# The last stage of a graph network: GpSimd adds four of the eight sets of segments into an accumulator of its own, and the last group has five sets on TensorE

**Profiler page.** One profiled execution on the slowest core, in us unless ns is written; L12 is line 12 of the kernel. 1 busy time (PEld: TensorE's weight loads), 2 busy tenths in 40 slices (PEclk: granted clock), 3 DMA queues, 4 the chain that ended last, 5 costly groups with the idle time before them and its releaser, 6 DMA issues.

```text
span 843.5 us, 10707 instructions
## 1 busy us (share of the span) xinstructions
PE 779.4 (92%) x3028; PEld 507.7 (60%) x3028; DVE 601.8 (71%) x1569; ACT 219.9 (26%) x458; POOL 127.5 (15%) x150
## 2 busy tenths in 40 slices
PE   6898898898888999999999999789999999999968
PEld 2556365364465765666667564466686585685753
DVE  8876575765767534544453563699999999999995
ACT  7632123122220311311311311502503404305200
POOL 5000000000011000000000001631351261341000
PEclk9899899999999999999999999999999999999989
DMA  5912314224131333423333100661632443330000
GB/s 165 347 63 100 113 52 159 86 76 162 62 126 70 122 109 119 162 99 137 119 112 113 63 1 16 194 214 51 187 113 79 133 138 101 103 97 0 1 1 25
DMA packets 39335, 88.39 MB, mean 105 GB/s; under 512 B 3986, under 2 KB 4319, under 8 KB 39295
## 3 DMA queue, kind: packets, MB, share of 16 engines
q1 hardware_dynamic: 34656, 72.72, 25.4%
q0 software_dynamic: 4640, 15.21, 6.1%
HBM read 86.86 MB, written 1.05 MB: 104 GB/s over the span
## 4 chain that ended last, share of the span: by engine, by line
PE 70%; DVE 14%; issue 11%; DVEq 3%; POOL 1%; ACT 1%; ACTq 0%; POOLq 0%
PE PS L762 41%; PE PS L1071 15%; PE PS L1057 11%; DVE big L1521 2%; DVE h L1148 1%; DVE tail L1512 1%; PE PS L922 1%; PE PS L771 1%; DVE x L1584 1%; DVEq L1484 1%; DVEq L1488 1%; PE PS L967 1%; PE PS L871 1%; PE PS L797 1%; DVE xn L1361 1%
## 5 line engine op out<-in xcount | busy, mean ns | idle before, releaser
L762 PE MATMUL PS<-big 128*128 128x512 f32 (+1 forms) x368 | 137.5, 524 | 1.9 <-DVE big L1412 1.7
L1512 DVE SCALAR_TENSOR_TENSOR tail<-big,coef 128x448 f32 (+3 forms) x208 | 125.1, 614 | 4.8 <-issue 4.5
L1521 DVE TENSOR_TENSOR big<-big,tail 128x448 f32 (+3 forms) x208 | 115.3, 554 | 3.6 <-DVE tail L1512 2.5
L762 PEld LDWEIGHTS PS<-big 128*128 128x128 f32 x368 | 67.4, 190 | 64.1 <-issue 54.8
L762 PE MATMUL PS<-hT,big 128*128 128x256 f32 (+1 forms) x512 | 87.0, 329 | 4.4 <-ACT hT L685 4.4
L583 POOL DMA_INDIRECT big<-h_rows,src_i x58 | 75.7, 1304 | 83.4 <-PE PS L1057 60.8
L762 PEld LDWEIGHTS PS<-hT,big 128*128 128x128 f32 x512 | 77.5, 191 | 15.2 <-ACT hT L685 7.3
L553 POOL TENSOR_TENSOR rstd<-var,minus_half 128x1 f32<-128x1 f32 x34 | 20.5, 605 | 417.3 <-DVE var L1122 417.2
L1057 PE MATMUL PS<-big,hotd_more 128*128 128x512 f32 x152 | 66.0, 592 | 0.0
L1071 PE MATMUL PS<-hotd_more,tail 128*128 128x256 f32 x280 | 63.1, 379 | 0.0
L1071 PE MATMUL PS<-hotd_more,prods 128*128 128x256 f32 x260 | 58.6, 379 | 0.0
(11 more groups left out here) (208 smaller groups left out, 1063.7 us busy)
## 6 DMA issues: line engine op xcount, KB each, us to landing
big<-in_edge_attr_dram SPq DMA_DIRECT2D x32, 512.0 KB, 3.7
big<-in_L_gnn_vn_W_dram SPq DMA_DIRECT2D x12, 1024.0 KB, 5.3
big<-in_L_gnn_m_w_dram SPq DMA_DIRECT2D x8, 1024.0 KB, 5.4
big<-in_L_gnn_gcn_W_dram SPq DMA_DIRECT2D x7, 1024.0 KB, 5.3
big<-in_L_gnn_wv_dram SPq DMA_DIRECT2D x4, 1024.0 KB, 5.3
big<-in_L_gnn_wq_dram SPq DMA_DIRECT2D x4, 1024.0 KB, 5.4
big<-in_L_gnn_wk_dram SPq DMA_DIRECT2D x4, 1024.0 KB, 5.5
big<-in_L_gnn_wo_dram SPq DMA_DIRECT2D x4, 1024.0 KB, 5.3
```

What stands on the lines that cost most here:

```text
L762: return pe.matmul(o, lhsT, rhs, start=start, stop=stop)
L1512: dve.scalar_tensor_tensor(out=prod[:, slot, tiles, :], in0=xs[:, tiles, bass.ds(i1, EXT)], scalar=coef[:, row:row + 1], in1=xe[:, tiles, ...
L1521: dve.tensor_tensor(o, o, prod[:, slot, tiles, :], ALU.add)._wait_ge(path_step, max(product_at[slot], added_at[0])).then_inc(path_step, 1)
```

**Timings so far.**

| | before |
|---|---|
| time, median of 3 runs (lowest, highest) | 847.8 us (846.3, 848.04) |
| profiled execution: its own time, its span | 845.63 us, 843.5 us |
| busy share of the span: PE, DVE, ACT, POOL | 92%, 71%, 26%, 15% |
| chain that ended last: PE, DVE, issue | 70%, 14%, 11% |

**Computes.**

```python
    def _L3_gnn_ref(x_nodes, x_edges, path_coeffs, src, dst, path_indices):
        N_SEG, EXTENT, N_PATHS = 16, 32, 64
        x1 = x_nodes[src].reshape(-1, N_SEG, EXTENT)
        x2 = x_edges.reshape(-1, N_SEG, EXTENT)
        i1, i2, i3 = (path_indices[:, 0], path_indices[:, 1], path_indices[:, 2])
        contrib = path_coeffs[None, :, None] * x1[:, i1, :] * x2[:, i2, :]
        edge_out = jnp.zeros((x2.shape[0], N_SEG, EXTENT), x_nodes.dtype).at[:, i3, :].add(contrib)
        out = jnp.zeros((n_nodes, OP_SIZE), x_nodes.dtype).at[dst].add(edge_out.reshape(-1, OP_SIZE))
        return out
...
    h = jnp.maximum(_layernorm(x, axis=-1), 0.0)
    x = x + _L3_gnn_ref(h, edge_attr_512, L3_gnn_path_coeffs, src, dst, L3_gnn_path_indices)
    return x
```

**Change tried.** The last group gets five sets (3 to 7) in place of four, in the block order 3, 0, 4, 1, 5, 6, 7, 2, so VectorE sums 44 rows there and not 48. When sets 0, 2, 3 and 1 have been transposed into PSUM, ScalarE copies them to SBUF, and GpSimd, which has cleared `h`, adds their 16 pieces of 128x64 into `h`, one after the other. VectorE adds only sets 4 to 7 (16 pieces) into x, then `h` into x for each node tile, then the node sums as before. The transposes of sets 4 and 5 are placed one each behind the sums of a set.

```diff
--- before.py
+++ after.py
@@ -36,8 +36,8 @@
 BLOCK_ROWS = 8
 SETS = PATHS // BLOCK_ROWS
 ORDER = [[0, 1, 2, 3, 4, 5, 6, 7], [1, 2, 0, 3, 4, 5, 6, 7], [2, 0, 3, 1, 4, 5, 6, 7], [2, 0, 3, 1, 4, 5, 6, 7],
-         [4, 0, 5, 1, 6, 2, 7, 3]]
-SETS_OF = [8, 7, 6, 6, 4]
+         [3, 0, 4, 1, 5, 6, 7, 2]]
+SETS_OF = [8, 7, 6, 6, 5]
 SUMMED_OF = [PATHS - 4 * n for n in SETS_OF]
 SPLIT_ROWS, SPLIT_TILE = 12, SIZES[-1] // 2
 assert SETS_OF[0] == SETS
@@ -51,6 +51,7 @@
 SUM_AT = [2, 1, 4, 2, 1]
 SUMS_AT = 3
 ZERO_CUT = 7
+BY_POOL = 4
 HOT = 8
 LINKS = 28
 FILL_L1_IN, FILL_L3 = (11, 3), 8
@@ -201,6 +202,8 @@
             return hotd_xn[:, j, :] if j < 4 else hotd_more[:, j - 4, :]
 
         setcoef = sb("setcoef", [P, SETS])
+        turned_sums = part[SUMS_AT].rearrange("p j d -> p (j d)")[:, SETS * N:(SETS + BY_POOL) * N].rearrange(
+            "p (s t c) -> p s t c", s=BY_POOL, t=NT)
         set_sums = part[SUMS_AT].rearrange("p j d -> p (j d)")[:, 0:SETS * N].rearrange("p (s n) -> p s n", s=SETS)
 
         dst_i = region(2)[:, 0:ET].bitcast(I32)
@@ -325,6 +328,7 @@
 
         h_ready, hot_squared, hotd_ready, acc_zero, path_step, tile_summed, final = map(
             sem, ["h_ready", "hot_squared", "hotd_ready", "acc_zero", "path_step", "tile_summed", "final"])
+        spare_zero, placed, turned_kept = sem("spare_zero"), sem("placed"), sem("turned_kept")
         node_summed = sem("node_summed")
         set_ready, set_used, setcoef_set, sums_out, sums_turned = map(
             sem, ["set_ready", "set_used", "setcoef_set", "sums_out", "sums_turned"])
@@ -601,6 +605,21 @@
 
                     pool.wait_ge(tile_summed, START[g])
                     fetch_sources(g + 1)
+            pool.memset(h[:], 0.0).then_inc(spare_zero, 1)
+            pool.wait_ge(spare_zero, 1)
+            places = [pool.alloc_register(f"place{i}") for i in range(4 * BY_POOL)]
+            pool.wait_ge(setcoef_set, 1)
+            pool.load(places, set_path[0:1, 0:4 * BY_POOL])
+            for at in range(BY_POOL):
+                k = OUT_ORDER[at]
+                pool.wait_ge(turned_kept, at + 1)
+                for q in range(4):
+                    n = 4 * at + q
+                    if n:
+                        pool.wait_ge(placed, n)
+                    where = pool.snap(places[4 * k + q], min_val=0, max_val=(SEGS - 1) * EXT)
+                    o = h[:, :, bass.ds(where, EXT)]
+                    pool.tensor_tensor(o, o, turned_sums[:, at, :, q * EXT:(q + 1) * EXT], ALU.add).then_inc(placed, 1)
 
 
         @block.scalar
@@ -754,6 +773,11 @@
             for k in OUT_ORDER:
                 act.wait_ge(set_used, SET_AT[GROUPS - 1] + max(0, k - (SETS - SETS_OF[-1]) + 1))
                 act.activation(set_sums[:, k, :], set_bank(k), ACT.Copy, scale=setcoef[:, k:k + 1]).then_inc(sums_out, 1)
+                if k == 5:
+                    for at in range(BY_POOL):
+                        act.wait_ge(sums_turned, (2, 2, 4, 4)[at])
+                        act.activation(turned_sums[:, at, :, :], set_bank(OUT_ORDER[at]).rearrange("p (t c) -> p t c", t=NT),
+                                       ACT.Copy).then_inc(turned_kept, 1)
 
 
         @block.tensor
@@ -1088,7 +1112,7 @@
                 for i in range(SETS_OF[g]):
                     sum_set(g, i)
                     if g == GROUPS - 1 and i:
-                        turn_sums((0, 2, 4)[i - 1], (2, 4, 6)[i - 1])
+                        turn_sums((0, 2, 4, 5)[i - 1], (2, 4, 5, 6)[i - 1])
             turn_sums(6, 7)
             sum_tiles(GROUPS - 1, 0, SPLIT_TILE, STEP_AT[GROUPS - 1] + 2 * SUMMED_OF[-1])
             turn_sums(7, 8)
@@ -1574,14 +1598,20 @@
                 while waiting:
                     add_product(*waiting.pop(0))
                 assert step[0] == STEP_AT[g + 1]
-            set_regs = [r for some in regs for r in some][0:4 * SETS]
-            dve.load(set_regs, set_path[:])
-            for at, k in enumerate(OUT_ORDER):
-                dve.wait_ge(sums_turned, max(at + 1, (2, 2, 4, 4)[at] if at < 4 else 0))
+            set_regs = [r for some in regs for r in some][0:4 * (SETS - BY_POOL)]
+            dve.load(set_regs, set_path[0:1, 4 * BY_POOL:4 * SETS])
+            for at in range(BY_POOL, SETS):
+                k = OUT_ORDER[at]
+                dve.wait_ge(sums_turned, at + 1)
                 turned = set_bank(k).rearrange("p (t c) -> p t c", t=NT)
                 for q in range(4):
-                    o = x[:, :, bass.ds(bounded(set_regs[4 * k + q]), EXT)]
+                    where = set_regs[4 * (k - BY_POOL) + q]
+                    o = x[:, :, bass.ds(bounded(where), EXT)]
                     link(dve.tensor_tensor(o, o, turned[:, :, q * EXT:(q + 1) * EXT], ALU.add))
+            dve.wait_ge(placed, 4 * BY_POOL)
+            for t in range(NT):
+                ins = dve.tensor_tensor(x[:, t, :], x[:, t, :], h[:, t, :], ALU.add)
+            link(ins)
             for t in range(NT):
                 dve.wait_ge(node_summed, t + 1)
                 dve.tensor_tensor(x[:, t, :], PS[:, t, :], x[:, t, :], ALU.add).then_inc(final, 1)
```

**Effect.** Run time stayed within half a per cent, down by 0.42%.

| | before | after |
|---|---|---|
| time, median of 5 runs each (lowest, highest) | 846.9 us (843.59, 848.04) | 842.64 us (842.38, 843.87) |
| ratio of the times, 95% interval | | 0.9958 (0.9940 to 0.9976) |
| profiled execution: its own time, its span | 845.63 us, 843.5 us | 842.64 us, 840.6 us |

The kernel became faster by 0.42%, which is 3.6 us of 846.9, with an interval of 2.0 to 5.1 us; the two medians lie 4.3 us apart. The forecast was 2.4 us less, from 847.8 to 845.4 us, in a range of 843.8 to 847.2; the measured 842.64 us lies under the range.

The account below looks back on a forecast made before the run. VectorE was to set the last group's pace, TensorE's tail following, with two nearly equal bounds at the end. The last addition at 838.5 instead of 840.91 us gave -2.4 us, so 847.8 became 845.4 us, range 843.8 to 847.2.

Parts of the forecast that it names:

- what sets the end: Last group: two nearly equal bounds, TensorE's sums ending at 840.06 us and VectorE's 32 additions at 839.58 us.
- TensorE's tail: TensorE's sums at the end of the last group, released by VectorE's first half: 21.1 us, ending near 837.8 us.
- halving the additions alone: End of the last group: halving VectorE's additions without the fifth set would win only about 0.2 us.
- the price of the fifth set: Last group: four rows less (4.2 us), four products more (1.96 us); first half ends about 2.2 us earlier, near 816.7 us.
- strongest way to the other side: Last group: GpSimd's additions hold VectorE up during the first half; 4.5 us lost would make it 849.9 us.
- the step from the stage to the time: Whole kernel: the last group's gain of 2.4 us taken off 847.8 us gives 845.4 us.

**Why the kernel became faster, and where the prediction missed.**

**The main cause is the fifth set on TensorE, not the additions on GpSimd.** The last stage, from the last group's first set products to VectorE's last addition, shrank from 78.1 to 76.2 us with the whole change. With the fifth set alone (its block order and transposes with it), and VectorE adding all 32 pieces at the end, it took 75.7 us and the kernel ran at 0.9959 of the time before (0.9947 to 0.9972). With GpSimd's additions alone it took 79.6 us and the kernel ran at 1.0018 (1.0004 to 1.0031).

**Right: what sets the end.** The prediction said that VectorE's first half releases TensorE's tail of about 21 us, that both engines' ends lie close together, and that halving the additions alone wins nearly nothing. From the start of TensorE's first-half sums to the last addition it took 21.94 us before, 21.95 us with five sets alone, and 21.81 us with the change. So 16 pieces less on VectorE are worth 0.13 us; 0.2 us were forecast. One thing was closer than the prediction has it: in the kernel before, TensorE was ready only 0.17 us ahead of VectorE's release. In a second profiled execution of that kernel TensorE shows no wait there, and the stage took the same 78.1 us.

**Right: the price of the fifth set.** Four rows less and four products more were to end the first half 2.2 us earlier. With five sets alone TensorE's sums began 2.45 us earlier in the stage. TensorE was to fit 5.4 us more into its idle 6.16 us and be ready 0.4 us ahead of VectorE; it was ready 0.8 us ahead with five sets alone and 1.4 us in the changed kernel, and its wait for set 7 was gone.

**Wrong: GpSimd's additions as free beside VectorE.** The prediction put this only into its strongest way to the other side, with 4.5 us lost, and put it at nothing in the sum, with no row for it. It cost 0.6 us: in the changed kernel the sums began 54.34 us into the stage, and 53.72 us with five sets alone. The half-width products took 0.47 us beside GpSimd's additions and 0.41 us without them. When the additions were held back to the second half, the slow products went there too (mean 467 ns against 421 in the first half) and the stage fell by 0.61 us, to 75.5 us. With this term the stage's sum comes out: 2.4 us forecast, 0.62 lost to GpSimd, 0.25 more from the fifth set and 0.07 less at the end give the measured 1.96 us. The Trainium skill, "SBUF — State Buffer", section "Who interferes with whom", says that a VectorE instruction with two SBUF inputs contends with a GpSimd instruction that reads SBUF. The half-width products agree with it; the half-width additions, which also read two SBUF inputs, stayed at 0.35 us. By the section "Summary: rules for kernel authors" of the same page of the Trainium skill the second to issue blocks fully until the first ends. Here the measurement decides otherwise: all of GpSimd's additions but the first were recorded at 0.35 to 0.49 us in the changed kernel, and a half-width product beside them lost 0.06 us.

**Wrong: the step from the stage to the time.** The prediction took 2.4 us off 847.8 us, the median of three runs, and its range went 1.6 us below the sum. This is the step that put the measured 842.64 us outside the range: it lies 2.8 us under the sum, although the stage gave less than was forecast, 1.96 us. The level it started from was not firm. With two runs more the same kernel's median was 846.9 us, and twelve later runs went from 843.54 to 849.97 us. The page before had a sign of it: the profiled execution, from which the sum's rows were read, took 845.63 us, less than the lowest of the three runs (846.3 us), and 2.4 us off that is 843.2 us, already under the range. In six profiled executions of five kernels the start of the last group lay between 761.98 and 765.69 us; the unchanged kernel's stage repeated to 0.02 us, and from the end of VectorE's first group to the start of its last, all six agree to 0.05 us (179.48 to 179.53 us). So the stage was known to a fraction of a microsecond, and the first 586 us, which come before everything that the change edits, moved by 3.7 us. The range had to hold that and did not.

**What stays open.** The ratio says 3.6 us less, with 2.0 to 5.1 us as its interval; the stage and the store behind it account for 2.1 us, inside the interval at its lower end. The fifth set alone measured 3.5 us where its stage gives 2.4, and although its stage is 0.48 us shorter than that of the whole change, its time is no shorter. That more than the spread of the executions stands behind the last microsecond is neither shown nor ruled out by these runs, and what makes the first 586 us vary stays open.

**What to carry to other kernels.**

When two engines end at nearly the same time, look for the event that releases both; a piece of work moved off one of them wins only the small gap, while an earlier release moves both. Work that is moved to GpSimd is not free beside VectorE: put it into a stretch where VectorE does not release another engine, which here took 0.61 us off the stage by one wait, too little to show in the kernel's time (0.9961 of the time before, against 0.9958). And when a change is worth a few microseconds of one stage, forecast the stage from the rows and take the range of the total from how far single executions of the whole kernel lie apart.

**What the hardware showed that was not expected.**

The slowdown beside GpSimd differed by shape. A row on VectorE is one product and one addition. With GpSimd's additions but without the fifth set, the 128x64 additions ran beside full-width rows (128x384), which went from 1.00 to 1.19 us, with both the product (0.61 to 0.67 us) and the addition (0.55 to 0.67 us) longer. In the changed kernel they ran beside half-width rows (128x192), which went from 0.60 to 0.66 us, with only the product longer and the addition at 0.35 us as before. GpSimd in turn started an addition every 0.66 us beside half-width rows; when it was held back to VectorE's second half, its last four came every 0.50 us, after VectorE's products had ended.

TensorE's idle time was paid twice. In the stretches of 3.7 to 5.8 us below, from the view by stretches of the kernel before (busy us and instructions of PE, PEld, DVE, ACT and POOL, then the granted clock), it idles for set 7's products, then runs at half clock (0.50, which is 1.2 GHz), then is back near full clock:

```profile
805.00:810.80 5.80, 0.00 (x0) 0.00 (x0) 5.34 (x11) 0.00 (x0) 0.00 (x0) 0.74 0.00 0
810.80:814.50 3.70, 3.62 (x9) 2.90 (x10) 3.00 (x11) 0.00 (x0) 0.00 (x0) 0.50 0.00 0
814.50:818.90 4.40, 4.29 (x23) 3.59 (x21) 4.37 (x16) 0.47 (x1) 0.00 (x0) 0.99 0.00 0
```

In this execution of the kernel before, that stayed hidden behind VectorE's first half by 0.17 us; in the second profiled one TensorE no longer waited for VectorE. With GpSimd's additions but without the fifth set, TensorE idled for 7.42 us, set 7's matmuls took 0.78 us longer than before, and TensorE came last. With the whole change the clock stayed at 1.00 through the same part of the stage (803 to 816 us).
